# First attention: row sums of the unmasked key blocks added up on GpSimd, then multiplied by ones once per chunk

## What was changed

For a group of the first attention, the four unmasked key blocks of chunk 1 (kb 0 to 3) no longer go through `sums`. GpSimd adds the exponentials of these blocks head by head into a new buffer `total` (three additions a head, twelve a group), and TensorE multiplies ones by `total` once, behind the `sums` of kb 4. `quad_done` of an added block is counted by `values`; an exponential that reuses its buffer also waits for the additions. Chunk 0, the diagonal blocks and the second attention keep their work. The planner is told the new costs, so the order of steps is planned anew.

```diff
--- before.py
+++ after.py
@@ -52,6 +52,19 @@
 
 
 QUAD_LIST = [(c, kb, off) for c in range(CHUNKS) for kb, off in key_blocks(c)]
+ADDS = CB - 1
+
+
+def is_added(g, q):
+
+    c, kb, _ = QUAD_LIST[q]
+    return g < FIRST2 and kb < CB * c
+
+
+def adds_before(g, q, h):
+
+    _, kb, _ = QUAD_LIST[q]
+    return GROUP * (ADDS * g + max(kb, 1) - 1) + h + 1
 
 
 def max_items():
@@ -131,7 +144,7 @@
         self.chain_done = self.since = 0.0
         self.special, self.drains = [], deque()
         self.loaded, self.rows_in = {}, {}
-        self.used, self.exps, self.chunk_at = {}, {}, 0.0
+        self.used, self.exps, self.added, self.chunk_at = {}, {}, {}, 0.0
         self.sums_gone, self.flips, self.flipped = False, 0, 0.0
         self.passed = set()
         self.marks = []
@@ -418,9 +431,14 @@
         g, q = divmod(n, QUADS)
         c, kb, off = QUAD_LIST[q]
         cost = max(2 * P, BANK - off) * 0.4375 + 6
-        slot = self.used[n - PROBS] if n >= PROBS else 0.0
+        slot = max(self.used[n - PROBS], self.added.get(n - PROBS, 0.0)) if n >= PROBS else 0.0
         done = self.on_bank("score", g, (q, h), cost, (BANK - off) * 0.83 + 70, ready, slot)
         self.score += 1
+        if is_added(g, q) and kb:
+            self.pool = max(self.pool, done) + 1060
+            self.added[n] = self.pool + 60
+            if kb == 1:
+                self.added[n - 1] = self.added[n]
         if h == GROUP - 1:
             if kb >= CB * c:
                 self.pool = max(self.pool, done + 130) + 640
@@ -432,9 +450,12 @@
         c, kb, off = QUAD_LIST[q]
         done = self.on_pe(2 * (BANK - off) * 0.885, ready, True)
         self.add("values", g, q)
-        if g < FIRST2:
+        if g < FIRST2 and not is_added(g, q):
             done = self.on_pe(2 * (BANK - off) * 0.885, 0, True)
             self.add("sums", g, q)
+            if c and kb == CB:
+                done = self.on_pe(2 * BANK * 0.885, self.added[self.value - 1], True)
+                self.add("total", g, q)
         self.used[self.value] = done
         self.value += 1
         if kb == CB * (c + 1) - 1:
@@ -495,6 +516,7 @@
         stack = sb("stack", [P, RING, GROUP, SEQ], F32R, both)
         probs = sb("probs", [P, PROBS * GROUP, BANK], F32, both)
         sum_inv = sb("sum_inv", [P, BANK], F32, both)
+        total = sb("total", [P, GROUP, BANK], F32, both)
         turn_inv = sb("turn_inv", [P, CB, GROUP, 1], F32, both)
         wide_inv = sb("wide_inv", [P, CB, GROUP, LATENT], F32, both)
         max_of = sb("max_of", [P, GROUP, SB], F32, both)
@@ -600,6 +622,7 @@
         stack_in = [sem(f"stack_in{r}") for r in range(RING)]
         max_in = [sem(f"max_in{r}") for r in range(RING)]
         inverse_ready, widened = sem("inverse_ready"), sem("widened")
+        added, summed = sem("added"), sem("summed")
 
         x1_ready, x1_stored, rescale_ready, h_ready = sem("x1_ready"), sem("x1_stored"), sem("rescale_ready"), sem("h_ready")
         turning_done, qk_turned, qk_stored = sem("turning_done"), sem("qk_turned"), sem("qk_stored")
@@ -686,8 +709,27 @@
                     pool.wait_ge(turning_done, 4 * b + 2)
                     pool.tensor_tensor(second[:, part], second[:, part], cos[:, part], ALU.mult).then_inc(turning_done, 1)
 
+            def add_up(s):
+
+                q, h = s.what
+                _, kb, _ = QUAD_LIST[q]
+                at = GROUP * ((QUADS * s.g + q) % PROBS) + h
+                first = GROUP * ((QUADS * s.g + q - 1) % PROBS) + h
+                if kb == 1:
+                    if h == 0 and s.g:
+                        pool.wait_ge(summed, s.g)
+                    other = probs[:, first, :]
+                else:
+                    pool.wait_ge(added, adds_before(s.g, q - 1, h))
+                    other = total[:, h, :]
+                pool.sem_inc(mask_turn, 1)
+                pool.wait_ge(probs_ready, s.unit + 1)
+                pool.tensor_tensor(total[:, h, :], probs[:, at, :], other, ALU.add).then_inc(added, 1)
+
             quad = n_masked = 0
             for s in PLAN.steps:
+                if s.kind == "score" and is_added(s.g, s.what[0]) and QUAD_LIST[s.what[0]][1]:
+                    add_up(s)
                 if s.kind == "score" and s.what[1] == GROUP - 1:
                     c, kb, off = QUAD_LIST[s.what[0]]
                     quad = QUADS * s.g + s.what[0]
@@ -910,6 +952,8 @@
                 quad = QUADS * s.g + q
                 if h == 0 and quad >= PROBS:
                     act.wait_ge(quad_done, quad - PROBS + 1)
+                    if is_added(*divmod(quad - PROBS, QUADS)):
+                        act.wait_ge(added, adds_before(*divmod(quad - PROBS, QUADS), GROUP - 1))
                 act.wait_ge(scores_ready, s.unit + 1)
                 act.activation(probs[:, GROUP * (quad % PROBS) + h, off:], score_ps[:, s.bank, off:], ACT.Exp,
                                scale=KDIM ** -0.5 if s.g < FIRST2 else HD2 ** -0.5).then_inc(probs_ready, 1)
@@ -1123,7 +1167,7 @@
                     last = pe.matmul(value_ps[LATENT * h:LATENT * h + (LATENT if s.g < FIRST2 else HD2 + 1), off:], v,
                                      probs[:, GROUP * (quad % PROBS) + h, off:],
                                      start=kb == 0, stop=True, skip_group_check=True)
-                if s.g >= FIRST2:
+                if s.g >= FIRST2 or is_added(s.g, s.what):
                     last.then_inc(quad_done, 1)
 
             def sums(s):
@@ -1131,8 +1175,15 @@
                 for h in range(GROUP):
                     last = pe.matmul(sum_ps[LATENT * h:LATENT * (h + 1), off:], ones[:, 0:LATENT],
                                      probs[:, GROUP * ((QUADS * s.g + s.what) % PROBS) + h, off:],
-                                     start=kb == 0, stop=True, skip_group_check=True)
+                                     start=kb == CB * c, stop=True, skip_group_check=True)
                 last.then_inc(quad_done, 1)
+
+            def sums_of_total(s):
+                pe.wait_ge(added, adds_before(s.g, s.what - 1, GROUP - 1))
+                for h in range(GROUP):
+                    last = pe.matmul(sum_ps[LATENT * h:LATENT * (h + 1), :], ones[:, 0:LATENT], total[:, h, :],
+                                     start=False, stop=True, skip_group_check=True)
+                last.then_inc(summed, 1)
 
             def flip(s):
 
@@ -1241,6 +1292,8 @@
                     values(s, exps[s.g, s.what], masks_of[s.g, s.what])
                 elif s.kind == "sums":
                     sums(s)
+                elif s.kind == "total":
+                    sums_of_total(s)
                 elif s.kind == "flip" or s.kind == "turn":
                     flip(s)
                 elif s.kind == "spread":
```

## The program it belongs to

```python
# x: 4 sequences of 1024 tokens, 128 wide; first attention: 16 heads, one shared latent of 32
q_blhd = jnp.einsum('bld,dhk->blhk', x_bld, Wq)
latent_bll = jnp.einsum('bld,dc->blc', x_bld, Wkv_down)
k_blhd = jnp.einsum('blc,chk->blhk', latent_bll, Wk_up)
v_blhd = jnp.einsum('blc,chk->blhk', latent_bll, Wv_up)
attn = jnp.einsum('bqhd,bkhd->bhqk', q_blhd, k_blhd) / jnp.sqrt(jnp.asarray(HD, dtype=x_bld.dtype))
mask = (jnp.arange(l)[None, :] <= jnp.arange(l)[:, None])[None, None]
attn = jax.nn.softmax(jnp.where(mask, attn, neg_inf), axis=-1)
y_blhd = jnp.einsum('bhqk,bkhd->bqhd', attn, v_blhd)
return jnp.einsum('bqhd,hdo->bqo', y_blhd, Wout)
...
# the whole: _L0_ffn_ref is layernorm, a second causal attention (16 heads of 8, rope),
# then layernorm and 8 experts, of which each token takes 2
x = x + _layernorm(_L0_attn_ref(_layernorm(x, axis=-1), L0_attn_Wq, ...), axis=-1)
x = x + _layernorm(_L0_ffn_ref(_layernorm(x, axis=-1), ...), axis=-1)
```

## Baseline

| what | value |
| --- | --- |
| median of three executions | 1809.9 us |
| the profiled execution, its own time | 1810.96 us |
| its span in the profile | 1809.2 us |
| TensorE busy | 1561.8 us (86%) |
| VectorE busy | 1170.5 us (65%) |
| ScalarE busy | 817.9 us (45%) |
| GpSimd busy | 358.2 us (20%) |
| mean granted TensorE clock | 0.922 of full speed |

### Profiler output for the unedited kernel

How to read it: one execution, slowest core, us unless ns; L and a number is a source line. 1 busy time by engine, 2 the same in 40 slices (tenths; PEclk the granted TensorE clock), 3 DMA queues, 4 the chain that set the end, 5 groups by cost and what they waited for, 6 DMA issues and landing times. The chain is left out here.

```text
span 1809.2 us, 28224 instructions
## 1 busy us (share of the span) xinstructions
PE 1561.8 (86%) x9809; PEld 900.5 (50%) x9809; DVE 1170.5 (65%) x3512; ACT 817.9 (45%) x1857; POOL 358.2 (20%) x469
## 2 busy tenths in 40 slices
PE   4789999999999999999999998999999999439930
PEld 3444554545454445555455555554555554328820
DVE  3674666758568566776667878787878873413326
ACT  1125455354435445354554654565544637013312
POOL 1001111012111211013220131122114104035532
PEclk9769999999999999999998998899988989569975
DMA  3311111112112021210111124011101000014441
GB/s 82 70 36 33 31 37 34 25 36 82 36 37 48 2 83 36 48 37 33 53 24 31 35 107 166 19 31 31 26 15 49 20 2 13 21 39 125 118 106 47
DMA packets 69416, 86.18 MB, mean 48 GB/s; under 512 B 12955, under 2 KB 54954, under 8 KB 68761
## 3 DMA queue, kind: packets, MB, share of 16 engines
q1 hardware_dynamic: 65176, 79.07, 16.6%
q0 software_dynamic: 4096, 5.30, 0.9%
HBM read 31.72 MB, written 29.43 MB: 34 GB/s over the span
## 5 line engine op out<-in xcount | busy, mean ns | idle before, releaser
L1462 DVE CUSTOM_DVE_ANT_0 tile_ps<-tile_ps,late_key 128x128 f32<-128x128 f32 (+7 forms) x1024 | 757.5, 782 | 307.2 <-PE tile_ps L1087 302.5
L914 ACT ACTIVATE probs<-score_ps 128x512 f32<-128x512 f32 (+3 forms) x1536 | 671.6, 494 | 613.8 <-PE score_ps L1106 602.5
L699 POOL TENSOR_SCALAR_AFFINE_SELECT probs<-probs 128x512 f32<-128x512 f32 x256 | 166.2, 650 | 976.5 <-ACT probs L914 976.2
L1106 PE MATMUL score_ps<-stack,latent 98*128 98x512 f32 (+2 forms) x768 | 268.5, 403 | 23.9 <-ACT probs L914 17.1
L1087 PE MATMUL tile_ps<-stack,q_all 96*128 96x512 f32 (+2 forms) x768 | 241.8, 406 | 19.2 <-DVE max_of L1462 18.0
L1087 PE MATMUL tile_ps<-latent,stack 96*128 96x512 f32 (+2 forms) x768 | 231.4, 394 | 13.9 <-DVE max_of L1462 9.2
L1106 PE MATMUL score_ps<-q_all,stack 104*128 104x512 f32 (+2 forms) x768 | 233.7, 389 | 2.4 <-ACT probs L914 2.1
L1087 PEld LDWEIGHTS tile_ps<-stack,q_all 96*128 96x128 f32 x768 | 134.2, 206 | 138.5 <-DVE max_of L1462 92.3
L1106 PEld LDWEIGHTS score_ps<-stack,latent 98*128 98x128 f32 x768 | 136.6, 189 | 133.4 <-ACT probs L914 68.5
L1087 PEld LDWEIGHTS tile_ps<-latent,stack 96*128 96x128 f32 x768 | 125.5, 198 | 119.6 <-DVE max_of L1462 89.2
L1106 PEld LDWEIGHTS score_ps<-q_all,stack 104*128 104x128 f32 x768 | 138.7, 200 | 78.3 <-ACT probs L914 56.0
(11 more groups left out here) (164 smaller groups left out, 1214.7 us busy)
## 6 DMA issues: line engine op xcount, KB each, us to landing
stack<-q_high SPq DMA_DIRECT2D x128, 128.0 KB
stack<-q_low SPq DMA_DIRECT2D x64, 128.0 KB
q_all<-q_scratch SPq DMA_DIRECT2D x48, 128.0 KB
stack<-k_scratch SPq DMA_DIRECT2D x192, 32.0 KB
expert_in<-slots_in SPq DMA_DIRECT2D x8, 516.0 KB, 5.7
q_scratch<-products SPq DMA_DIRECT2D x8, 512.0 KB, 3.1
slots_in<-attended SPq DMA_DIRECT2D x2, 2048.0 KB, 10.7
token_out<-attended SPq DMA_DIRECT2D x2, 2048.0 KB, 18.6
```

Of the source, the lines that this page charges most:

```text
L699: pool.affine_select(out=part, in_=part, compare_op=ALU.is_ge, fill=0.0, base=0, pattern=[[0, GROUP], [1, P]], channel_multiplier=-1).then ...
L914: act.activation(probs[:, GROUP * (quad % PROBS) + h, off:], score_ps[:, s.bank, off:], ACT.Exp, scale=KDIM ** -0.5 if s.g < FIRST2 else H ...
L1106: pe.matmul(bank_at(s)[:, start:], keys_of(s.g, h, ROWS2, slice(P * kb, P * (kb + 1))), queries_of(s.g, h, ROWS2, slice(BANK * c + start, ...
L1462: ins = dve.tensor_tensor_reduce(row, row, late_key[:, SEQ - keys:], 1.0, MASKED, ALU.add, ALU.max, max_of[:, h, qb:qb + 1])
```

## Expected

TensorE was taken to set the pace in the first attention, so 50 us of saved work, less 12 us for waits and reshuffled order, left a gain of about 38 us: 1772 us, range 1757 to 1797 us.

## On the chip

The edit hardly moved the run time (+0.49%).

The kernel with the change took 1819.19 us (median of five executions, 1817.17 to 1823.64) against 1809.9 us before: a ratio of 1.0049, 95% interval 1.0029 to 1.0069. It is slower by 9 us, where TensorE was relieved of 50 us of work. (The kernel before has five executions here, with the same median.) The profiled execution took 1817.17 us, with a span of 1815.4 us.

A forecast was written before the change was run, and what follows sets the result against it.

The forecast's parts named there:

- What TensorE saves: First attention, TensorE: each of 16 groups loses three full-width `sums` net, 3.1 us a group, 50 us in all.
- 12.6 us a group ... on an engine with more than 80% of the stage idle. On average it fits: First attention, GpSimd: twelve additions, 201 us in all, fit on average in a group of 48 us, though locally tight.
- The duration of an addition: GpSimd, first attention: 1.05 us each, costed from an elementwise operation of this shape with two inputs.
- 12 us for such waits: First attention: deduction for local waits on GpSimd's additions, mask and `probs` buffer reuse, and reshuffled order; under 1 us a group.
- The clock as the way to the other side: First attention: waits for GpSimd bring TensorE's clock to 0.93, adding some 54 us, about 1815 us.
- the 8 in 100: Chance given to the clock's fall or a GpSimd stall over 3 us a group; also to slower by over 0.2%.

## Looking back

### Why the prediction was wrong

**The main cause.** The kernel is slower because the additions on GpSimd hold up VectorE, and TensorE waits for VectorE. Without the additions the changed kernel took 1769.6 us; with additions of the same length that nobody waits for it took 1822.6 us, which is the changed kernel's loss (ratios to before of 1.0047 and 1.0049). The additions lengthened VectorE's busy time by 56 us in that pair (518.5 to 574.5 us in the first attention), nearly all of it in instructions that work in SBUF alone. TensorE's idle time went from 30.5 to 64.8 us, and the growth is waits for VectorE. Its granted clock, 1.00 all through the stage without additions, stood at half for 51 us, and its busy time went from 713.5 to 734.2 us. Idle and busy time together are 55 us.

**What TensorE saves: right.** The prediction took 3 full-width sums from each of 16 groups, at 1.04 us, for 50 us. In the kernel without additions the sums fell by just that, the first attention by 44 us (788 to 744) and the kernel by 41 us.

**"12.6 us a group ... on an engine with more than 80% of the stage idle. On average it fits": the step that failed.** It asked whether GpSimd has the time, and not what else stands still while it works, so the price of GpSimd's work to VectorE stood in the sum at nothing. The page showed VectorE busy 66 to 73%, and I read that as slack that the change would not touch. It was touched: a VectorE instruction of 32 columns went from 0.18 us to 1.57 us on average and 3.35 us at most, and the additions took back 50 us, more than the 41 us that the kernel gained without them.

**The duration of an addition: mis-sized.** It was taken from a product of the same shape that took 1.05 us; the addition took 1.28 us, for 248 us in all and not 201. GpSimd was no limit itself, yet the kind of addition mattered: additions of 1.04 us, of a block with itself, in the new order gave 1793.3 us, and those of 1.28 us, of two blocks, gave 1822.6 us. Which of the two differences counts is open.

**"12 us for such waits": wrong in kind and size.** The waits meant were those for GpSimd, for the mask and for the buffers of the exponentials. They are nearly nothing: in the changed kernel TensorE stood idle 0.7 us for masks at the values, and ScalarE 7.1 us for additions. What the additions cost by way of VectorE was about 50 us.

**The clock as the way to the other side: it came, smaller.** The prediction priced a mean clock of 0.93 in the stage, should waits for GpSimd open gaps, at 54 us, and gave it 8 in 100. The mean was 0.97: half clock for 51 of 794 us, with TensorE busy 16 us longer than without the additions. The gaps came from VectorE and not from GpSimd. Before 379.18 us, for instance, TensorE waited 1.63 us for a maximum, and the clock stands at half from 380.9 to 384.3 us; yet the gap of 2.56 us before 706.45 us is followed by no half clock for 87 us. That the gaps are what lowered the clock is therefore not shown. What is shown is that the additions do it in the new order (51 us at half clock against none) and not in the old one, where 199 us of them left the clock at full speed. That the time came out slower, as the 8 in 100 said, is not to the credit of this mechanism: it explains 16 to 21 us of the 50.

**What stays open.** The idle part (34 us) and the clock's part (16 to 21 us) are read from traces, and no run held one still. Nor is it shown why most holds ended with one GpSimd instruction and some only after several, or whether the new order suffers because additions meet VectorE's instructions more often or because VectorE has less slack. It was not tried how much of the holds a plan would avoid that kept additions clear of VectorE's SBUF instructions. The kernel before with additions of 1.04 us took 1.3 us more than its own time, within its uncertainty, where the same additions in the new order cost 24 us: the order of steps counts.

### What to carry to other kernels

Before moving work to an idle GpSimd, list VectorE's elementwise instructions that work in SBUF alone and that another engine waits for: the price is their hold, and no busy share shows it. Cutting GpSimd's instructions into smaller ones without pauses did not free VectorE here; it cost 99 us more, part of it because the pieces took longer in sum. Cost an instruction from a row with the same operation and the same kind of operands, and try the gain and the moved work apart: the saving alone and the additions alone told here what the whole could not.

### What the runs showed of the hardware

- GpSimd's addition of 128x512 float32 took 1.28 us with two different input blocks and 1.04 us with the same block as both inputs; a piece of 128x128 took 0.45 us, so four pieces are 1.8 us.
- Elementwise instructions of VectorE that work in SBUF alone (negated maxima, square root, rotary products) were held by GpSimd's additions; this held for one with one SBUF input and for one with two. The layernorm's statistics (0.28 us), the long maxima with one operand in PSUM (1.24 us) and the copies out of PSUM were not.
- Most holds ended with GpSimd's running instruction (44 of 53 in the changed kernel, 40 of 41 beside additions of a block with itself). Some went on through GpSimd's unbroken run: 3.35 us behind additions of 1.28 us, and up to 11.55 us behind additions of 0.45 us.
- GpSimd is held too: nine of the 192 additions took 2.24 to 2.26 us and not 1.28, each of them beside a rotary product of VectorE (128x1024, two inputs in SBUF), which took up to 2.2 us and not 1.2.
- In the order of the kernel before, 192 additions of 1.04 us left the time within 0.32% and the granted clock at full speed.
